# Attention in a transformer block: both query halves of a head in one loop

## The edit

One call now handles a head with both query halves. In each step the score matmuls of half 0 and of half 1 are issued, then the P·V matmuls of both halves for the step before. Score banks and accumulators belong to a query half instead of alternating. There are four p_t tiles instead of two, and the spread reciprocal has a tile of its own (rbc). Both epilogues of a head are issued in a row, between the step-0 score matmuls of the next head and the rest of it; each waits for the one before over the shared banks. Loops over the output rows are as before.

```diff
@@ -255,9 +255,10 @@
         s.stage = [s.av(A_STG + i * 512, 128, 256) for i in range(2)]
         s.ohx = s.av(0, 128, T)
         s.outh = [s.ohx] + s.q_fm[:DC - 1]
-        s.p_t = [s.av(4 * 1024 + i * 2048, 128, 1024) for i in range(2)]
-        s.recip_row = s.av(8 * 1024, 1, 1024)
-        s.wout_sb = [s.av(10 * 1024 + i * 2048, 128, 1024) for i in range(DC)]
+        s.p_t = [s.av(4 * 1024 + i * 2048, 128, 1024) for i in range(4)]
+        s.recip_row = s.av(12 * 1024, 1, 1024)
+        s.rbc = s.av(30 * 1024, 128, 1024)
+        s.wout_sb = [s.av(14 * 1024 + i * 2048, 128, 1024) for i in range(DC)]
         s.xbf_st = [s.av(A_K + i * 1024, 128, 512) for i in range(2)]
         s.xsq_st = [s.av(A_K + 2048 + i * 1024, 128, 512) for i in range(2)]
         s.mr_row = s.av(A_K + 4096, 1, 512, F32)
@@ -492,15 +493,10 @@
         self.stb_guard = {}
         self.pt_guard = {}
         self.pv_guard = {}
+        self._rbc_g = None
         pend = None
-        ui = 0
         for h in range(H):
-            for qh in range(2):
-                ctx = self.attn_unit(h, qh, ui % 2)
-                if pend is not None:
-                    self.attn_epilogue(*pend)
-                pend = ctx
-                ui += 1
+            pend = self.attn_pair(h, pend)
         self.attn_epilogue(*pend)
         b.join()
 
@@ -650,84 +646,95 @@
         b.wait("scalar", tb)
         b.emit("scalar", lambda e, psb=psb: e.copy(s.mneg_col[:], psb), inc=s.SS)
 
-    def attn_unit(self, h, qh, par):
+    def attn_pair(self, h, pend):
         b, s = self.b, self
         off = (h % 2) * 64
-        pvb = 2048 + par * 1024
         qt = s.q_fm[h // 2]
         kt = s.k_fm[h // 2]
-        ptok = None
-
-        def emit_pv(kc):
-            nonlocal ptok
-            bp = kc % 2
-            etok = self._au_etok[bp]
-            b.wait("tensor", etok)
-            if kc == 0:
-                b.wait("tensor", self.pv_guard.get(par))
-            for half in range(2):
-                ptok = b.emit("tensor", lambda e, kc=kc, h=h, half=half, bp=bp,
-                              pvb=pvb: e.matmul(
-                    self.PS[0:DH + 1, pvb + half * 512:pvb + (half + 1) * 512],
-                    s.v_tm[kc][:, h * (DH + 1):(h + 1) * (DH + 1)],
-                    s.p_t[bp][:, half * 512:(half + 1) * 512],
-                    start=(kc == 0), stop=(kc == TC - 1)),
-                    inc=(s.TS if half == 1 else None))
-            self.pt_guard[bp] = ptok
-
-        self._au_etok = {}
-        for kc in range(TC):
-            bp = kc % 2
-            pss = self.bank(2 * bp, n=2)
-            b.wait("tensor", self.stb_guard.get(bp))
+        ptoks = [None, None]
+        etoks = [{}, {}]
+
+        def emit_st(qh, kc):
+            pss = self.PS[0:128, qh * 1024: qh * 1024 + 1024]
+            b.wait("tensor", self.stb_guard.get(qh))
             tokS = None
             for half in range(2):
-                tokS = b.emit("tensor", lambda e, pss=pss, kt=kt, qt=qt, kc=kc,
-                              half=half, off=off, qh=qh: e.matmul(
+                tokS = b.emit("tensor", lambda e, pss=pss, kc=kc, half=half,
+                              qh=qh: e.matmul(
                     pss[:, half * 512:(half + 1) * 512],
                     kt[off:off + 64, ts(kc)],
                     qt[off:off + 64, qh * 1024 + half * 512:qh * 1024 + (half + 1) * 512],
                     start=True, stop=True), inc=(s.TS if half == 1 else None))
+            pi = qh * 2 + kc % 2
             b.wait("scalar", tokS)
-            b.wait("scalar", self.pt_guard.get(bp))
-            etok = b.emit("scalar", lambda e, pss=pss, bp=bp: e.activation(
-                s.p_t[bp][:], pss, AF.Exp, bias=s.mneg_col[:]), inc=s.SS)
-            self.stb_guard[bp] = etok
-            self._au_etok[bp] = etok
+            b.wait("scalar", self.pt_guard.get(pi))
+            etok = b.emit("scalar", lambda e, pss=pss, pi=pi: e.activation(
+                s.p_t[pi][:], pss, AF.Exp, bias=s.mneg_col[:]), inc=s.SS)
+            self.stb_guard[qh] = etok
+            etoks[qh][kc % 2] = etok
+
+        def emit_pv(qh, kc):
+            pvb = 2048 + qh * 1024
+            pi = qh * 2 + kc % 2
+            b.wait("tensor", etoks[qh][kc % 2])
+            if kc == 0:
+                b.wait("tensor", self.pv_guard.get(qh))
+            for half in range(2):
+                ptoks[qh] = b.emit("tensor", lambda e, kc=kc, half=half, pi=pi,
+                              pvb=pvb: e.matmul(
+                    self.PS[0:DH + 1, pvb + half * 512:pvb + (half + 1) * 512],
+                    s.v_tm[kc][:, h * (DH + 1):(h + 1) * (DH + 1)],
+                    s.p_t[pi][:, half * 512:(half + 1) * 512],
+                    start=(kc == 0), stop=(kc == TC - 1)),
+                    inc=(s.TS if half == 1 else None))
+            self.pt_guard[pi] = ptoks[qh]
+
+        for kc in range(TC):
+            emit_st(0, kc)
+            emit_st(1, kc)
+            if kc == 0 and pend is not None:
+                self.attn_epilogue(*pend)
             if kc > 0:
-                emit_pv(kc - 1)
-        emit_pv(TC - 1)
-        return (h, qh, par, ptok)
-
-    def attn_epilogue(self, h, qh, par, ptok):
+                emit_pv(0, kc - 1)
+                emit_pv(1, kc - 1)
+        emit_pv(0, TC - 1)
+        emit_pv(1, TC - 1)
+        return (h, ptoks[0], ptoks[1])
+
+    def attn_epilogue(self, h, ptok0, ptok1):
         b, s = self.b, self
-        pvb = 2048 + par * 1024
-        b.wait("vector", ptok)
-        b.wait("vector", self.stb_guard.get(1))
-        trc = b.emit("vector", lambda e, pvb=pvb: e.reciprocal(
-            self.PS[0:1, 1024:2048], self.PS[DH:DH + 1, pvb:pvb + 1024]), inc=s.VS)
-        b.wait("scalar", trc)
-        tcp = b.emit("scalar", lambda e: e.copy(
-            s.recip_row[:], self.PS[0:1, 1024:2048]), inc=s.SS)
-        b.wait("tensor", tcp)
-        tb = None
-        for half in range(2):
-            tb = b.emit("tensor", lambda e, half=half: e.matmul(
-                self.PS[0:64, 1024 + half * 512:1024 + (half + 1) * 512],
-                s.ones[0:1, 0:64], s.recip_row[:, half * 512:(half + 1) * 512],
-                start=True, stop=True), inc=(s.TS if half == 1 else None))
-        b.wait("scalar", tb)
-        rbe = b.emit("scalar", lambda e: e.copy(
-            s.p_t[0][0:64, 0:1024], self.PS[0:64, 1024:2048]), inc=s.SS)
-        self.stb_guard[1] = rbe
-        b.wait("vector", rbe)
-        ot = s.outh[h // 2]
-        orows = slice((h % 2) * 64, (h % 2) * 64 + 64)
-        tm = b.emit("vector", lambda e, ot=ot, orows=orows, qh=qh, pvb=pvb: e.tensor_tensor(
-            ot[orows, qh * 1024:(qh + 1) * 1024],
-            self.PS[0:64, pvb:pvb + 1024], s.p_t[0][0:64, 0:1024], ALU.mult), inc=s.VS)
-        self.pv_guard[par] = tm
-        self.pt_guard[0] = tm
+        prev_rbe = None
+        for qh, ptok in ((0, ptok0), (1, ptok1)):
+            pvb = 2048 + qh * 1024
+            b.wait("vector", ptok)
+            b.wait("vector", self.stb_guard.get(1))
+            b.wait("vector", prev_rbe)
+            trc = b.emit("vector", lambda e, pvb=pvb: e.reciprocal(
+                self.PS[0:1, 1024:2048], self.PS[DH:DH + 1, pvb:pvb + 1024]), inc=s.VS)
+            b.wait("scalar", trc)
+            tcp = b.emit("scalar", lambda e: e.copy(
+                s.recip_row[:], self.PS[0:1, 1024:2048]), inc=s.SS)
+            b.wait("tensor", tcp)
+            tb = None
+            for half in range(2):
+                tb = b.emit("tensor", lambda e, half=half: e.matmul(
+                    self.PS[0:64, 1024 + half * 512:1024 + (half + 1) * 512],
+                    s.ones[0:1, 0:64], s.recip_row[:, half * 512:(half + 1) * 512],
+                    start=True, stop=True), inc=(s.TS if half == 1 else None))
+            b.wait("scalar", tb)
+            b.wait("scalar", self._rbc_g)
+            rbe = b.emit("scalar", lambda e: e.copy(
+                s.rbc[0:64, 0:1024], self.PS[0:64, 1024:2048]), inc=s.SS)
+            self.stb_guard[1] = rbe
+            prev_rbe = rbe
+            b.wait("vector", rbe)
+            ot = s.outh[h // 2]
+            orows = slice((h % 2) * 64, (h % 2) * 64 + 64)
+            tm = b.emit("vector", lambda e, ot=ot, orows=orows, qh=qh, pvb=pvb: e.tensor_tensor(
+                ot[orows, qh * 1024:(qh + 1) * 1024],
+                self.PS[0:64, pvb:pvb + 1024], s.rbc[0:64, 0:1024], ALU.mult), inc=s.VS)
+            self.pv_guard[qh] = tm
+            self._rbc_g = tm
 
 
     def moe(self):
```

## The program it belongs to

```python
attn = softmax(einsum('bhqd,bhkd->bhqk', q, k) / sqrt(64), axis=-1)
out = einsum('bhqk,bhkd->bhqd', attn, v)
x = x + out.transpose(0, 2, 1, 3).reshape(B, T, C) @ W_out + b_out
```

## Where the time went without the edit

| | us |
|---|---|
| time before, median of 2 runs | 7644.0 (7642.85 to 7645.14) |
| the profiled execution, its own time | 7675.83 |
| its span, slowest core | 7674.3 |
| PE busy | 5441.5 (71%) |
| ACT busy | 2232.5 (29%) |
| DVE busy | 1828.9 (24%) |
| exponentials, L693, 1,024 of them | 1133.8 |
| P·V matmuls, L670, 2,048 | 1084.0 |
| score matmuls, L686, 2,048 | 1053.4 |
| reciprocals, L707, 64 | 419.8 |

### Profiler output for the unedited kernel

The page is one execution under the profiler, slowest core; times in us unless marked ns, Lnnn a source line. Parts: engine busy times, 40 slices in busy tenths (PEclk is TensorE's granted clock), DMA queues, the critical chain, the costliest instruction groups (busy, mean ns, idle before and its releaser), DMA issues.

```text
span 7674.3 us, 64184 instructions; the slowest of 8 cores (7611.6 to 7674.3 us)
## 1 busy us (share of the span) xinstructions
PE 5441.5 (71%) x23468; PEld 2188.4 (29%) x23468; DVE 1828.9 (24%) x2707; ACT 2232.5 (29%) x3687; POOL 227.6 (3%) x433
## 2 busy tenths in 40 slices
PE   2888787787467657776766766597877877455777
PEld 0541111111142224444444443361111111212323
DVE  4731211212423421121211213422112121510101
ACT  1254444443120001101010011245444444133332
POOL 0000000000000010000000000000000000000000
PEclk8975555555557788888888888795555555677888
DMA  1110000000013337747477372010000000011224
GB/s 46 23 20 3 0 0 0 0 0 0 1 22 51 62 59 133 130 71 132 71 127 132 66 132 44 15 21 11 0 0 0 0 0 0 0 21 24 47 33 96
DMA packets 59580, 306.60 MB, mean 40 GB/s; under 512 B 7536, under 2 KB 7936, under 8 KB 29456
## 3 DMA queue, kind: packets, MB, share of 16 engines
q0 software_dynamic: 57952, 285.67, 21.8%
q1 hardware_dynamic: 1328, 16.84, 0.6%
HBM read 579.65 MB, written 8.39 MB: 77 GB/s over the span
## 4 chain that ended last, share of the span: by engine, by line
PE 62%; DVE 14%; DMA 12%; ACT 7%; issue 4%; DVEq 1%; POOL 0%; ACTq 0%; POOLq 0%; PEldq 0%
PE ps L670 12%; PE ps L686 11%; DVE ps L707 5%; PE ps L539 4%; PE ps L1336 4%; DMA arena<-wu_s 4%; DMA arena<-wd_s 4%; PE ps L1109 3%; PE ps L1242 3%; PE ps L1397 3%; PE ps L1169 2%; PE ps L1172 2%; PE ps L1203 2%; ACT arena L693 2%; PE ps L519 2%
## 5 line engine op out<-in xcount | busy, mean ns | idle before, releaser
L693 ACT ACTIVATE arena<-ps,mnegc 128x1024 bf16<-128x1024 f32 x1024 | 1133.8, 1114 | 875.0 <-PE ps L686 789.8
L670 PE MATMUL ps<-arena 128*65 128x512 bf16 x2048 | 1084.0, 632 | 126.0 <-ACT arena L693 126.0
L686 PE MATMUL ps<-arena 64*128 64x512 bf16 x2048 | 1053.4, 617 | 17.7 <-ACT arena L720 16.7
L707 DVE RECIPROCAL ps<-ps 1x1024 f32<-1x1024 f32 x64 | 419.8, 6560 | 1942.3 <-ACT arena L693 1942.3
L1169 PE MATMUL ps<-arena 128*128 128x256 bf16 x2048 | 499.4, 290 | 197.8 <-DMA arena<-wu_s 184.6
L1172 PE MATMUL ps<-arena 128*128 128x256 bf16 x2048 | 498.4, 290 | 0.0
L670 PEld LDWEIGHTS ps<-arena 128*65 128x65 bf16 x2048 | 191.8, 144 | 985.8 <-issue 985.8
L539 PE MATMUL ps<-wbuf,arena 128*128 128x256 bf16 x3072 | 401.9, 274 | 47.6 <-DMA rows<-bqkv 47.4
L1203 PE MATMUL ps<-arena 128*128 128x512 bf16 x1024 | 296.4, 456 | 196.2 <-DMA arena<-wd_s 182.3
L1336 PE MATMUL ps<-arena 128*128 128x512 bf16 x1024 | 333.5, 498 | 107.6 <-ACT arena L1325 107.6
L715 PE MATMUL ps<-arena,one 1*64 1x512 bf16 x128 | 65.8, 615 | 437.6 <-ACT arena L710 437.6
(11 more groups left out here) (175 smaller groups left out, 4922.6 us busy)
## 6 DMA issues: line engine op xcount, KB each, us to landing
arena<-wg_s POOLq DMA_DIRECT2D x64, 1024.0 KB, 11.9
arena<-wu_s POOLq DMA_DIRECT2D x64, 1024.0 KB, 17.2
arena<-wd_s POOLq DMA_DIRECT2D x64, 1024.0 KB, 9.4
arena<-wsd_s POOLq DMA_DIRECT2D x64, 256.0 KB, 3.9
wbuf<-w_s POOLq DMA_DIRECT2D x64, 256.0 KB, 3.9
arena<-w_s POOLq DMA_DIRECT2D x16, 1024.0 KB, 7.9
arena<-wsg_s POOLq DMA_DIRECT2D x8, 1024.0 KB, 8.4
arena<-wsu_s POOLq DMA_DIRECT2D x8, 1024.0 KB, 12.8
```

The lines of the kernel that those rows point to most:

```text
L670: pvb=pvb: e.matmul(self.PS[0:DH + 1, pvb + half * 512:pvb + (half + 1) * 512], s.v_tm[kc][:, h * (DH + 1):(h + 1) * (DH + 1)], s.p_t[bp][ ...
L686: half=half, off=off, qh=qh: e.matmul(pss[:, half * 512:(half + 1) * 512], kt[off:off + 64, ts(kc)], qt[off:off + 64, qh * 1024 + half * 5 ...
L693: etok = b.emit("scalar", lambda e, pss=pss, bp=bp: e.activation(s.p_t[bp][:], pss, AF.Exp, bias=s.mneg_col[:]), inc=s.SS)
L707: trc = b.emit("vector", lambda e, pvb=pvb: e.reciprocal(self.PS[0:1, 1024:2048], self.PS[DH:DH + 1, pvb:pvb + 1024]), inc=s.VS)
```

## A guess before measuring

The prediction took TensorE to bound the loop in both attention stages at the 1.2 GHz level. Stalls of +42 us and last epilogues of +3 us, +45 us on 7,644 us, gave 7,690 us, range 7,600 to 7,730 us.

## Timing with the edit

Faster: a run takes 1.1% less time than it did.

The changed kernel took 7576.11 us in the median of 15 runs (7556.55 to 7701.49), the kernel before, run beside it, 7663.55 us (14 runs, 7642.85 to 7809.15). In some executions one die runs at a lower clock, and these are left out of every comparison here; without them the ratio is 0.9894, 95% interval 0.9868 to 0.992, so of 7,644 us some 81 us are gone (61 to 101 us). The forecast was 7,690 us, 46 us slower, with a range from 7,600 to 7,730 us.

What follows compares the result with a forecast made beforehand.

Steps and rivals of the forecast that it cites:

- step rate and clock should stay: Attention loop: the same matmuls in the same proportion keep the step at 1.95 us and the clock at 1.2 GHz.
- the 1.95 us step: Attention loop before the change: score matmuls start every 1.95 us, holding one score group and one P·V group.
- both epilogues of a head would stand in TensorE's way one after the other: Between heads: TensorE waits through both epilogues, a stall of 21.8 us per head against 20.4 us before.
- +45 us for the epilogues: Attention stages: 30 stalls grow about 1.4 us each, 42 us; two last epilogues, now exposed, add some 3 us.
- The way named for the other side: Attention loop: clock rises to 2.4 GHz, ScalarE sets 1.22 us steps, saving near 750 us; faster by over 2%: 0.11.
- run 62 us without a break: Attention loop: 62 us of unbroken, grouped matmuls on TensorE would let the clock rise to 2.4 GHz, giving about 6,940 us.

## Looking back

### Why the prediction was wrong

**The main cause of the measured outcome.** TensorE pays for each change between a matmul that contracts 64 rows (scores) and one that contracts 128 (P·V): in the kernel before, two score matmuls took 0.96 us and two P·V matmuls 0.99 us, where the columns at 1.2 GHz need 0.85 us. A pair of changes, there and back, costs 0.245 us. The changed kernel puts four scores and then four P·V matmuls behind each other, in 1.81 and 1.85 us, and so makes half as many changes. A step of both halves went from 3.91 to 3.66 us: 16 x 0.247 = 3.9 us less per head, 126 us over the 32 heads of both layers. With the groups split again and all else kept, a head went from 80.45 to 83.74 us, 105 us over the 32 heads, and the kernel back to 1.0014 times the one before (0.9962 to 1.0066). With the kernel before and only its steps grouped in twos, so that neighbouring matmuls of a group have other weights, the ratio was 0.9837 (0.9784 to 0.9891). With both kinds of matmul at 128 rows, or both at 64, every group of two took 0.85 us at the same 1.2 GHz, so the 0.245 us was gone while order, waits and signals stayed the same (these two versions compute another attention). The Trainium skill says in "TensorEngine Tiling (Array Packing)", Key Properties, that changing the tiling mode drains TensorE, where taking another tile of the same mode does not. By that rule 64 rows after 128 would cost and 64 after 64 would not; the traces agree, and they give the price, 0.11 us towards P·V and 0.14 us back at 1.2 GHz. Whether another tile of the same mode is free, no run here shows.

**The step that failed.** The prediction said: step rate and clock should stay, as the same matmuls run in the same proportion. It took the 1.95 us step as a property of the matmuls. It is partly one of their order: 1.71 us of columns and 0.245 us of changes. With the order changed, the step of both halves fell from 3.91 to 3.66 us, a term of -126 us that the prediction put at nothing. The start times showed a hint of this before the change, as 0.96 us for two matmuls of 512 columns is more than 2 x 0.427 us; the prediction read the step from start to start and never compared it with its columns.

**What was right: where the gain was not.** The prediction said that both epilogues of a head would stand in TensorE's way one after the other and cost 21.8 us per head against 20.4 us, 23.7 us between the score groups on both sides. Measured were 23.8 us between the groups and 80.45 - 16 x 3.66 = 21.9 us per head. All that the change does beside the order (four p_t tiles, a tile for the broadcast reciprocal, the paired epilogues) gave no gain: with the alternating order put back, a head took 83.74 us, 0.9 us more than the 82.85 us before. What each of the three does alone was not tried.

**The sum, corrected.** +45 us for the epilogues as forecast, -126 us for the changes that are saved, -12 us for the clock (below; 0.43 us per head in the first loop, 0.35 us in the second) make -93 us. The two attention loops measured -92 us from first to last reciprocal, the whole kernel -81 us (-101 to -61).

**The way named for the other side** was a clock at 2.4 GHz for the whole loop, worth 750 us, because matmuls are grouped and run 62 us without a break. In the changed kernel the granted clock is still 0.50 inside the loop (below), and the gain came by a way that was not named. Nothing in the prediction stood for a gain of about 1%, and its range began at 7,600 us, above the 7,563 us that came.

### What to carry to other kernels

Compare the start-to-start time of a group of matmuls with its columns over the granted clock. What is left over once per group, independent of its length, is a price of switching, and here grouping matmuls of equal row count halved it for two more SBUF tiles. Where the operands allow it, the same row count for both kinds removes it, as both versions with equal row counts showed. Do not hang both epilogues of a pair on one spot of an in-order engine: a head's two cost 21.9 us there against 20.4 us apart. The version with only the steps grouped had the fastest run that still computed attention, 7523.94 us against 7556.55 us.

### What the runs showed of the hardware beyond that

The weight loads show a sign of what a change of row count does. In the kernel before, the first load of a P·V group started only with the group's first matmul (both at 1105.74 us), 0.11 us later than the columns before it would need. With both kinds of matmul at 64 rows it started 0.18 us ahead of its matmul (1091.04 and 1091.22 us), while the matmul before was still running, and nothing was left over. Whether the late load or something else at the change sets the 0.11 and 0.14 us, these runs do not separate.

In these runs unbroken work of TensorE did not by itself bring the higher clock. In the changed kernel, windows within and at the end of a head's loop (columns: us, busy us (x count) of PE, PEld, DVE, ACT, POOL, granted clock, DMA share, GB/s):

```profile
1043.00:1083.00 40.00, 40.00 (x88) 10.42 (x86) 0.00 (x0) 23.03 (x23) 0.00 (x0) 0.50 0.00 1
```

```profile
1003.00:1005.00 2.00, 2.00 (x6) 0.72 (x5) 0.00 (x0) 1.84 (x2) 0.00 (x0) 0.50 0.00 0
1005.00:1007.00 2.00, 2.00 (x7) 0.74 (x6) 0.00 (x0) 0.00 (x0) 0.00 (x0) 0.72 0.04 8
1007.00:1009.00 2.00, 0.60 (x3) 0.09 (x1) 0.00 (x0) 1.73 (x2) 0.00 (x0) 1.00 0.00 0
```

40 us of continuous matmuls, half of them of 64 rows, leave the clock at 0.50, the 1.2 GHz level. It rises in some heads during the eight 128-row P·V matmuls in a row that end a head (0.50, 0.72 and 1.00 in the three windows above), in others just behind them, too late to be of much use: 0.4 us per head in the mean. With the scores at 128 rows too, at the same 0.85 us per group, it rose within a few us in every unit looked at, to 0.98, and the kernel took 7031.01 us. With both kinds at 64 rows it stayed at 0.50 over 16 us of unbroken work, and the kernel took 7430.07 us. The Trainium skill, in "TensorE: Matmul & The Clock Gate", What's actually happening, has the clock follow how busy the array has been recently. By that alone the 40 us and the 16 us, busy throughout, should have run at 2.4 GHz; these traces show otherwise, and the measurement decides. Whether the rows themselves matter or something that goes with them was not tried.
